# GpSimd's order in the time-shift stage: the collected rows' power ahead of the next batch's expert sums

## The edit

In GpSimd's loop the power for the rows collected in this step comes ahead of the pair sums of the next batch. The set of instructions is the same.

```diff
                 if live(n, 5):
                     pool_rstd(pool, n - 5, rdone)
+                if live(n, 0):
+                    pool_rstd(pool, n, 0, collect_stats, collect_rstd)
                 if n + 1 < NB:
                     add_pairs(n + 1)
-                if live(n, 0):
-                    pool_rstd(pool, n, 0, collect_stats, collect_rstd)
                 if n >= LEAD:
                     cross1(n - LEAD)
```

## The program it belongs to

```python
out = out.at[slots_token].add(Yf)            # layer 0: four expert rows for each token
...
def _layernorm(x, axis=-1, eps=1e-05):
    m = jnp.mean(x, axis=axis, keepdims=True)
    v = jnp.var(x, axis=axis, keepdims=True)
    return (x - m) / jnp.sqrt(v + eps)
...
x_cat = jnp.roll(x, -shift_len, axis=1)      # layer 1, x here is the normalised x
x_shift = jnp.einsum('btd,ed->bte', x_cat, W_shift) * g + x * (1.0 - g)
x_norm = (x_shift - mu) * jax.lax.rsqrt(var + LN_EPS) * ln_gamma + ln_beta
k = jnp.einsum('btd,sd->bts', x_norm, W_key)
v = jnp.einsum('btd,sd->bts', x_norm, W_value)
wkv = jnp.exp(-u * jax.nn.sigmoid(k)) * v
state = state * w + wkv_t                    # a scan along the 128 rows
output = jnp.einsum('bts,ds->btd', states, W_output)
```

## The kernel as it stood

| | |
|---|---|
| time, median of 3 runs | 918.23 us (917.39 to 918.83) |
| the profiled execution, its own time | 918.99 us |
| its span in the profile | 917.2 us |
| TensorE matmul busy | 777.1 us (85%) |
| VectorE busy | 584.4 us (64%) |
| ScalarE busy | 400.4 us (44%) |
| GpSimd busy | 353.7 us (39%) |

### Profiler output for the unedited kernel

How to read it: one execution, slowest core, us unless ns; L and a number is a source line. 1 busy time by engine, 2 the same in 40 slices (tenths; PEclk the granted TensorE clock), 3 DMA queues, 4 the chain that set the end, 5 groups by cost and what they waited for, 6 DMA issues and landing times.

```text
span 917.2 us, 21846 instructions
## 1 busy us (share of the span) xinstructions
PE 777.1 (85%) x7619; PEld 487.4 (53%) x7619; DVE 584.4 (64%) x1812; ACT 400.4 (44%) x1067; POOL 353.7 (39%) x480
## 2 busy tenths in 40 slices
PE   2889999888899999988939948887899999889990
PEld 0556666554455555554626525554355555457860
DVE  5868888735345577768616657887555665565554
ACT  1334444321557766662103323433477777214440
POOL 4100001103112223677754444554344455643550
PEclk9989999988989999999979978999799999799995
DMA  5990000001455100140017957320011111124437
GB/s 180 421 393 8 3 2 3 2 1 54 161 206 208 30 25 25 56 150 6 4 32 220 278 163 260 92 87 0 24 37 36 36 60 42 64 82 130 150 114 275
DMA packets 71499, 94.49 MB, mean 103 GB/s; under 512 B 12183, under 2 KB 62513, under 8 KB 70240
## 3 DMA queue, kind: packets, MB, share of 16 engines
q1 hardware_dynamic: 63376, 82.10, 27.2%
q0 software_dynamic: 8016, 11.00, 3.6%
HBM read 50.03 MB, written 52.77 MB: 112 GB/s over the span
## 4 chain that ended last, share of the span: by engine, by line
PE 49%; DVE 17%; issue 12%; POOL 9%; DMA 6%; SPq 4%; ACT 3%; POOLq 0%; DVEq 0%; ACTq 0%
PE bank L783 10%; POOL xp_dram L1583 4%; PE bank L830 4%; PE bank L2170 3%; PE bank L1185 3%; PE bank L807 3%; DMA c_e<-xp_dram 2%; PE bank L776 2%; DVE c_max L984 2%; DVE a_top L661 2%; PE bank L2183 2%; PE bank L1603 2%; POOL rstd L446 2%; SPq L1138 2%; PE bank L468 2%
## 5 line engine op out<-in xcount | busy, mean ns | idle before, releaser
L912 ACT ACTIVATE c_e<-bank 128x512 f32<-128x512 f32 x256 | 132.0, 604 | 70.5 <-PE bank L830 49.6
L984 DVE TENSOR_REDUCE c_max<-bank 128x2 f32<-128x512 f32 x128 | 83.1, 682 | 70.2 <-PE bank L807 70.1
L446 POOL TENSOR_TENSOR rstd<-moments,minus_half 128x1 f32<-128x1 f32 x80 | 48.0, 600 | 191.8 <-DVE moments L440 191.4
L783 PE MATMUL bank<-c_e,c_vT 128*32 128x256 f32 x1024 | 69.4, 389 | 5.7 <-DVE c_att L972 5.7
L1583 POOL DMA_INDIRECT xp_dram<-both,m_slot x64 | 63.7, 995 | 21.0 <-issue 20.4
L783 PE MATMUL bank<-c_e,const 128*32 128x256 f32 x1024 | 67.9, 383 | 0.0
L1091 POOL TENSOR_TENSOR c_q<-c_qm,c_mx 128x512 f32<-128x512 f32 x16 | 20.3, 1266 | 113.8 <-ACT c_mx L934 113.8
L830 PE MATMUL bank<-c_q,c_k 32*128 32x256 f32 x512 | 58.0, 413 | 4.3 <-DVE c_max L984 4.0
L591 ACT ACTIVATE a_pT<-bank 76x512 f32<-76x512 f32 x64 | 32.7, 590 | 50.7 <-PE bank L518 50.7
L2260 POOL DMA_INDIRECT back_dram<-c_e,t_to x39 | 37.9, 972 | 40.6 <-DVE t_to L2214 30.6
L783 PEld LDWEIGHTS bank<-c_e,c_vT 128*32 128x32 f32 x1024 | 27.4, 110 | 42.7 <-issue 31.3
(11 more groups left out here) (298 smaller groups left out, 1815.2 us busy)
## 6 DMA issues: line engine op xcount, KB each, us to landing
xp_dram<-c_e SPq DMA_DIRECT2D x8, 2048.0 KB, 23.0
both<-back_dram SPq DMA_DIRECT2D x24, 512.0 KB, 4.7
back_dram<-both SPq DMA_DIRECT2D x16, 512.0 KB, 4.5
wgu<-in_W_gu SPq DMA_DIRECT2D x32, 256.0 KB, 3.9
d_x<-xp_dram SPq DMA_DIRECT2D x39, 128.5 KB, 2.1
c_vT_in<-in_contextT SPq DMA_DIRECT2D x32, 128.0 KB, 2.2
wdn<-in_W_down SPq DMA_DIRECT2D x32, 128.0 KB, 4.7
xp_dram<-both SPq DMA_DIRECT2D x5, 536.0 KB, 5.1
```

The costliest lines, as they stand in the source:

```text
L446: nc.gpsimd.tensor_tensor(rstd[:, bass.ds(b, 1)], moments[:, b, 1:2], minus_half[:, 0:1], ALU.pow).then_inc(ready or rstd_ready, 1)
L783: mm = nc.tensor.matmul(bank[32 * j:32 * j + 32, pv, den * D:den * D + D], w, c_e[:, b % 2, par, j, half * D:half * D + D], start=(par == ...
L912: nc.scalar.activation(c_e[:, b % 2, par, j, :], bank[:, banks[j], :], ACT.Exp, scale=scale).then_inc(cross["e_ready"], 1)
L984: nc.vector.tensor_reduce(c_max[:, t % 2, 0, :, at:at + 1], bank[:, ring0(t, 8 * par + j), :].rearrange("p (a m) -> p a m", a=2), AX.X, AL ...
```

## Measured

Change in run time: -0.42%.

The changed kernel took 915.4 us (median of 20 runs, 909.99 to 919.43), against 918.25 us for the kernel before beside it (20 runs, 913.97 to 922.69): a ratio of 0.9958, 95% interval 0.9941 to 0.9975. That is a gain of 0.42%, or 3.9 us (918.25 x 0.0042), with 2.3 to 5.4 us inside the interval. The two medians lie 2.9 us apart. The profiled execution took 915.96 us, with a span of 914.1 us.

A forecast was written before the change was run, and what follows sets the result against it. GpSimd's expert sums, delaying the power VectorE waits for, were taken to hold each time-shift step's end. Ten times 0.6 plus 0.5 gave 6.5 us, less some not passed on: 912.1 us, between 909.0 and 915.6.

The forecast's parts named there:

- the contention of the moved sums: Time-shift stage: moved GpSimd sums slowing VectorE's small operations beside them; thought unlikely to matter and given no time in the forecast.
- The forecast step: Regular time-shift step: h_all starts at 580.2 to 580.4 instead of 580.95 us, making the step about 5.1 us.
- The strongest way to the other side: Moved sums stretch h_all and the next two by 0.38 us each; ten steps end near 922 us; slower 0.05.
- ten steps of 0.6 us: Time-shift stage: the same 0.75 us stall stands in ten steps, each taken to win 0.6 us.
- the first steps: Start of the time-shift stage: held by TensorE and loads, expected to win 0.5 us in all.
- a next stage that does not pass all of the gain on: Behind the time-shift stage: some of the 6.5 us taken off as not passed on, giving 912.1 us.

## Looking back

### Why the prediction was right, and where its size was off

**What bounds the stage.** The prediction said that the expert sums on GpSimd, and not the moments, held the end of each step, by keeping the power waiting. That is shown, and it is the main cause of the gain. With the power first, VectorE's stall ahead of the normalisation (h_all) fell from 0.75 to 0.20 us a step; and when the sums were cut from 256 to 32 columns and the old order kept, the stall fell to 0.21 us and the step from 5.76 to 4.95 us (0.54 us of that is the stall).

**The size of a step.** The forecast was about 5.1 us, a gain of 0.55 to 0.75 us, taken as 0.6. Measured was 5.25 us, a gain of 0.51 us. The mis-sized term is the contention of the moved sums, which the sum put at nothing. The prediction held it for unlikely to matter, because "the moments and f_z would be freed of the sums at the same time". The moments were freed: 0.53 us fell to 0.16 us, and the operation behind them, f_z, the normalisation of the shifted rows, now starts 0.09 us after they start instead of 0.45 us. But f_z had never been held: 0.53 us beside the sums, 0.54 us without. And h_all, now beside the sums, went from 0.41 to 0.81 us. The account of one step is therefore 0.55 us of stall won, 0.36 us of moments won and 0.40 us of h_all lost: 0.51 us. The forecast step counted neither of the last two, as it left h_all's length and the end of f_z where they were, and they nearly cancel: that 0.51 us came so near to 0.6 us is in this part luck. The 0.40 us was shown by taking it away: with the sums at 32 columns in the changed order h_all took 0.41 us and the step 4.85 to 4.91 us.

**The strongest way to the other side** was the same mechanism: the moved sums would hold h_all and the two operations behind it by 0.38 us each. One of the three was held, by 0.40 us. The addition to x_sb behind it was not (0.41 us), nor was f_wkvx (0.33 us), nor the statistics behind that, bn (0.41 us): each of these reads PSUM. Moving the sums behind h_all freed it and held the scan f_state instead (0.42 to 0.70 us), whose two inputs both lie in SBUF.

What was held and what was not fits the Trainium skill's "SBUF — State Buffer", section "Who interferes with whom", which says that a VectorE instruction with two SBUF inputs contends with a GpSimd instruction that reads SBUF, that one in a mode that uses both its SBUF ports contends with GpSimd for a shared pair of ports, and that one with at most one SBUF input outside these modes does not. The lengths here agree: the moments and f_state have two SBUF inputs and were held (0.16 to 0.53 us, 0.42 to 0.70 us); f_z and the addition to x_sb read PSUM and were not (0.53 and 0.54 us, 0.41 us). h_all has one SBUF input and writes SBUF, and was held (0.41 to 0.81 us); that it runs in a mode with both ports no row shows.

**The sum over the stage.** Forecast were ten steps of 0.6 us and 0.5 us in the first steps, 6.5 us in all, with some taken off to 6.1 us. The stage became 5.05 us shorter (94.34 to 89.29 us). The ten h_all with a full stall gave 4.7 us: nine step distances of 0.51 us, and 0.16 us ahead of the first of them. The first steps gave 0.7 us. The prediction had them held by TensorE and loads; what was won there was won on VectorE, 0.84 us ahead of the very first h_all, of which 0.1 us was lost again in the steps behind it. In the old order the sums for the second batch follow those for the first at once (2.94 us without a break) and hold the first additions to x; in the new order they come behind the power, and the additions are free. Before, then after:

```profile
547.77 0.86 DVE L1886 TENSOR_TENSOR x_sb<-both,x_sb 128x256 f32<-128x256 f32 x1 [5.30 <-POOL both L1925]
548.67 0.83 DVE L1892 TENSOR_TENSOR x_sb<-both,x_sb 128x256 f32<-128x256 f32 x1
```

```profile
547.18 0.42 DVE L1886 TENSOR_TENSOR x_sb<-both,x_sb 128x256 f32<-128x256 f32 x1 [5.24 <-POOL both L1925]
547.64 0.42 DVE L1892 TENSOR_TENSOR x_sb<-both,x_sb 128x256 f32<-128x256 f32 x1
```

Behind the ten, 0.4 us was lost, since the last held h_all runs into a step that had no late power to win back. So 6.5 us was too large by 1.4 us: 1.3 us in the ten steps and 0.4 us at the end, with 0.2 us more than forecast at the start.

**What reaches the end.** The first comparison's gain was smaller than the stage's, 3.9 us by the ratio (2.3 to 5.4), though the difference is inside the interval. The prediction took 0.4 us off for a next stage that does not pass all of the gain on. No loss of a fixed size showed: run again, the changed kernel had a stage of 89.28 us and a rest of 276.05 us (276.57 us before), and its ratio was 0.9939, 5.6 us less. In the first profile the rest took 279.16 us, with TensorE's granted clock at 0.90 instead of 0.92 of full speed. When runs of the two kernels side by side were grouped by their mean granted clock, the changed kernel was 5.1 to 6.9 us faster in every group. The forecast of 912.1 us was thus 3.3 us below the measured 915.4 us; about 1 us of that is the stage (6.1 us forecast, 5.05 us won), and the remaining 2.2 us, by which the medians (2.9 us apart) fall short of the stage, lie within the noise: the interval reaches from 2.3 to 5.4 us. The measured time is only 0.2 us inside the upper bound of 915.6 us, much less than the spread of the runs, so that it fell inside is partly luck too.

### What to carry to other kernels

Where an engine runs in order, put the short operation that another engine waits for ahead of the long one that is read only a step later: here 0.55 us of power ahead of 1.4 us of sums was worth 0.51 us in each of the regular steps. A moved operation takes its contention with it, so before sizing such a move look at which operations of the other engine will stand beside it: those that were slow beside it before will be freed, and of the new neighbours ask where they read and write: here those that were held had two inputs in SBUF or went from SBUF to SBUF, and those that read PSUM were not held. When the whole time moves by less than a per cent, read the stage's own length from the trace and compare executions at a like granted clock; the stage of the changed kernel repeated to 0.01 us in two profiles (89.29 and 89.28 us) while its whole runs spread over 9 us.

### What the runs showed of the hardware

The hold beside a GpSimd sum depends on the VectorE operation's operands and on the length of the sum, not on the overlap alone. Beside sums of 256 columns h_all, from SBUF to SBUF, took 0.81 us instead of 0.41 us, and f_z, the same operation on as many columns but from PSUM, took 0.53 us against 0.54 us without them. Sums of 256 columns that began 0.07 us ahead of h_all did this; sums of 32 columns with the same lead left it at 0.41 us.

The hold may also go the other way. GpSimd's power for the shifted rows (f_rstd) took 0.99 us in the changed kernel and 0.55 us in the one with the sums behind h_all, while VectorE added the sums to x_sb from two SBUF inputs. Changed kernel, then the one with the sums behind h_all, GpSimd and VectorE in each:

```profile
576.21 0.99 POOL L1934 TENSOR_TENSOR f_rstd<-f_mom,minus_half 128x1 f32<-128x1 f32 x1 [1.12 <-DVE f_mom L1875]
576.39 0.40 DVE L1886 TENSOR_TENSOR x_sb<-both,x_sb 128x256 f32<-128x256 f32 x1
```

```profile
579.42 0.55 POOL L1934 TENSOR_TENSOR f_rstd<-f_mom,minus_half 128x1 f32<-128x1 f32 x1 [0.40 <-DVE f_mom L1875]
579.61 0.40 DVE L1886 TENSOR_TENSOR x_sb<-both,x_sb 128x256 f32<-128x256 f32 x1
```

In both the power begins ahead of the addition, by 0.18 and by 0.19 us. One later step of the second kernel, with a lead of 0.18 us (600.03 and 600.21 us), has 0.99 us as well. No kernel was run that varies this lead alone, so what lengthens the power stays open.

The same kernel's time followed the mean granted clock of the execution: the kernel before averaged 922.66 us below a clock of 0.9345 and 916.36 us above 0.9405, a wider difference than the change made.
